# A recommendation tower in float32: where the rows of the left-over tile come from, and where a one-hot step stands in ScalarE's order

## The chip, the cores and the metric

One NeuronCore of a Trainium2 chip runs the whole program. The metric is device time in microseconds (us), from one launch. Engines are named as in the profile: PE is TensorE, DVE is VectorE, ACT is ScalarE, POOL is GpSimd, SP is SyncE.

## What is computed

For 2048 samples, 16 embedding tables give 16 values each (`ids` chooses the rows). With a second input `r_x0` of 39 features x 16 columns per sample, a compressed interaction is formed, and then three dense layers. Cut to what matters:

```python
def rec(xl, x0, w, alpha, hv):                 # xl: (B, 16, 16), x0: (B, 39, 16)
    A  = jnp.repeat(x0, 16, axis=1)
    Bm = jnp.repeat(xl, 39, axis=2).reshape(B, 16 * 39, 16)
    return jnp.einsum('bnh,bnd,nk,khd,kd->bkh', A, Bm, alpha, w, hv[..., 0])

e = jnp.stack([tbl_s[ids[:, s]] for s in range(16)], axis=1)
z = rec(e, r_x0, w, alpha, hv).reshape(B, 256)
h = jnp.maximum(jnp.concatenate([z, dense_ctx], 1) @ W_top1 + b_top1, 0)
h = jnp.maximum(h @ W_top2 + b_top2, 0)
y = h @ W_top3
```

Because of the repeat and reshape, one embedding value (table s, column d, flat number i = 16 s + d) is multiplied with one feature f of `r_x0`, or, where a run of 39 crosses a border of 256, with two. So there are 256 (value, feature) pairs, and 38 values have a second pair.

## The kernel before

**Tiles.** Everything lies with pairs on partitions and samples along the free axis. Three tiles of pairs: the outer tile (8 tables that are looked up by one-hot matmuls, 128 rows), the inner tile (7 gathered tables, 112 rows, and the ninth looked-up table, 16 rows), and the left-over tile: the 38 second pairs, twice, once for each half of the columns h, which makes 76 rows.

**Samples.** There are 8 groups of 256 samples (`GROUPS`, `GB`), and 4 quarters of 512 (`QUARTERS`, `QB`) in which the one-hot lookups run; a quarter serves two groups.

**Per quarter.** SP loads the ids' low and high digits (`load_lows`, `load_highs`). ACT and, for the first five tables of quarter 0, DVE make one-hots (`make_onehots`). PE multiplies them with the tables in 11 steps (`look_up`), DVE masks each by the high digit (`take_rows`, L612), PE folds the masked rows (`fold_outer`, L723 to L728) into PSUM, and ACT copies them to `e_outer` (`copy_outer`, L469).

**Per group.** POOL gathers the seven tables with 14 indirect DMAs (L419) whose row numbers it takes from `idg_sb` in SBUF. PE transposes what they bring (`place_inner`, L736). ACT copies it to `e_inner` (`copy_inner`, L475). PE then spreads both tiles to the left-over rows: `spread_left` (L746, L748) multiplies `e_outer` and `e_inner` with two 0/1 matrices into the PSUM tile `left_ps`. DVE multiplies the values with four loaded units `xm` of 1 MB (`multiply`, L625) and the left-over unit `xl` with `left_ps` (`multiply_left`, L631). PE contracts the products (`contract` L759, `contract_left` L769), and runs the three dense layers of the group before (`layer1` L783 and L790, `layer2` L798, `layer3` L806).

**What sets the order.** Each engine's program is one list written by hand, and semaphores tie the lists together. On PE, a group is: `place_inner(g)`, two lookups, `layer1(g-1)`, two lookups, `spread_left(g)`, `contract(g, 0, *)`, more lookups or `fold_outer`, `contract(g, 1, 0)`, `layer2(g-1)`, `contract(g, 1, 1)`, `contract_left(g)`, `layer3(g-1)`. On DVE it is `multiply(g, 1, *)` with lookups' masks between, `multiply_left(g)`, and `multiply(g+1, 0, *)`. `multiply_left` waits for its load and for `left_spread`.

**The start of ACT's list** is `copy_outer(0)`, `make_onehots(1, 0)` (the second quarter's first five tables; it waits for the digits that `load_lows(1, 0)` brings), then the loop over the groups, which begins with `copy_inner(0)`. Ahead of it, ACT issues the loads of `dense_t`, `w1d`, `w1z` and `w2` (L507 to L510).

**POOL's list** is four memsets, the gathers of groups 0 and 1, `split_dense` (L400 to L410; it waits for the gathers of both groups and for the loads of `dense_t` and `w1d`, and splits the first layer's dense operands into two parts), and the gathers of groups 2 to 7. `layer1(0)` on PE and `load_left(1)` on SP wait for `split_dense`. SP's queue holds all big loads, in order of use; the sixth unit and later ones wait until a ring slot of `xm` is free.

Of the kernel before, what the change touches and what calls it, by code (L numbers as in the profile page):

```python
# [27 lines left out]
LOOKED_UP = [1, 3, 8, 12, 14, 15, 2, 9, 11]  # L28
GATHERED = [0, 4, 5, 6, 7, 10, 13]
NL, NG = len(LOOKED_UP), len(GATHERED)  # L30
# [30 lines left out]
def first_f(i):  # L61
    return REP * i // FLAT


def last_f(i):
    return (REP * i + REP - 1) // FLAT


def pair_tables():

    outer = [(first_f(s * D + d), s * D + d) for s in OUTER for d in range(D)]
    inner = [(first_f(s * D + d), s * D + d) for s in GATHERED + [LOOKED_UP[LAST]] for d in range(D)]
    extra = [(last_f(i), i) for i in range(FLAT) if last_f(i) != first_f(i)]
    left = extra * HH
    left = left + [(-1, -1)] * (P - len(left))
    return outer, inner, left, len(extra)


PAIRS_O, PAIRS_G, PAIRS_L, NX = pair_tables()
LROWS = NX * HH  # L80

# [46 lines left out]
def const_columns():  # L128
    at = 0
    for name, n in (("low", 1), ("minus_low", 1), ("high", 1), ("high_rest", 1), ("part", HH), ("b2", 2), ("w3", 2),  # L130
                    ("alpha", 3 * 4 * K), ("fold", 2 * 32), ("fold_rest", 4 * 32), ("fold_last", 32), ("spread_g", P),
                    ("spread_o", P), ("ident", P)):
        CONST[name] = slice(at, at + n)
        at += n
    return at
# [6 lines left out]
def shape_constants():  # L142
    c = np.zeros((P, NCONST), np.float32)
    p = np.arange(P)
    c[:, CONST["low"]] = p[:, None]
    c[:, CONST["minus_low"]] = -p[:, None]
    c[:, CONST["high"]] = p[:, None] // D
    c[:, CONST["high_rest"]] = 8 + p[:, None] % 32 // D
    hh = np.zeros((P, HH))
    hh[np.arange(LROWS), np.arange(LROWS) // NX] = 1  # L150
# [12 lines left out]
    c[:, CONST["fold_last"]] = last  # L163
    for name, pairs in (("spread_g", PAIRS_G), ("spread_o", PAIRS_O)):
        m = np.zeros((P, P))
        where = {i: r for r, (_, i) in enumerate(pairs)}
        for r, (_, i) in enumerate(PAIRS_L):
            if i in where:
                m[where[i], r] = 1
        c[:, CONST[name]] = m  # L170
    c[:, CONST["ident"]] = np.eye(P)
    return c


def dlrm_tower(nc, ids_l, ids_g, small_tables, tables, x0_main, x0_left, dense_t, w_hv, ranges, w1z, w1d, w2, consts,
               low_d, high_d, y):
    with ExitStack() as ctx:
# [60 lines left out]
        fold_rest = cc("fold_rest").rearrange("p (t c) -> p t c", t=4)  # L238
        fold_last, spread_g, spread_o = cc("fold_last"), cc("spread_g"), cc("spread_o")
        b2_sb, w3_sb = cc("b2"), cc("w3")  # L240
# [3 lines left out]
        look_ps = bank[0:2]  # L244
        outer_ps, inner_ps, left_ps, z_ps = bank[2:6]
        h1_ps = bank[6:8]
# [43 lines left out]
        inner_copied = sem("inner_copied")  # L290
        left_spread = sem("left_spread")
        product_ready = sem("product_ready")
# [134 lines left out]
        def _(act):  # L427
# [37 lines left out]
            def copy_outer(q):  # L465
                act.wait_ge(folded, q + 1)
                if q >= 2:
                    act.wait_ge(left_spread, 2 * (q - 1))
                act.activation(e_outer[:, q % 2, :], outer_ps[:, :], ACT.Copy).then_inc(outer_copied, 1)  # L469

            def copy_inner(g):
                act.wait_ge(transposed, g + 1)
                if g >= 2:
                    act.wait_ge(left_spread, g - 1)
                act.activation(e_inner[:, g % 2, :], inner_ps[:, g % 2 * GB:(g % 2 + 1) * GB], ACT.Copy).then_inc(inner_copied, 1)  # L475
# [59 lines left out]
        def _(dve):  # L535
# [147 lines left out]
        def _(pe):  # L683
# [55 lines left out]

            def spread_left(g):  # L740
                pe.wait_ge(inner_copied, g + 1)
                if g >= 1:
                    pe.wait_ge(left_ready, g)
                else:
                    pe.wait_ge(left_done, 1)
# [88 lines left out]
            for g in range(1, GROUPS):  # L834
# [85 lines left out]
```

## Time and profile before

| | |
|---|---|
| Median of 3 runs | 198.08 us (196.62, 198.08, 201.53) |
| The profiled execution | 197.04 us, its span 195.2 us |
| PE busy | 164.7 us (84%) |
| DVE busy | 132.4 us (68%) |
| POOL busy | 119.6 us (61%) |
| ACT busy | 63.6 us (33%) |
| DMA | 48.23 MB, 247 GB/s over the span |

The span is from the first to the last instruction in the trace; 1.84 us of the execution's own time lie around it. All instruction times below are counted from the span's start. A line such as L419 is a line of the kernel before. "Idle before" is how long an engine stood still ahead of an instruction, with the one that released it.

### The profile page before, as it was taken

Reading aid. Unit: us, or ns where it says so; the run is one execution under the profiler, and the core shown is the slowest. Engines: PE = TensorE matmul, PEld = TensorE weight load, DVE = VectorE, ACT = ScalarE, POOL = GpSimd, SP = SyncE. Lnnn points to the kernel's source line nnn. Section 1 sums busy time; section 2 is a strip of 40 time slices with the busy share of each in tenths; the row PEclk is TensorE's granted clock in tenths of the full one; section 3 lists DMA queues with packets and bytes.
Section 4 is the critical chain, followed back from the end, with each engine's and each line's share of the span. In section 5 each row is a group of like instructions: output and inputs, shape, how many; then the busy total and the mean of one; then the engine's idle time right before and its main releaser. Section 6 shows DMA issues by size and latency. Waiting matters only on the chain.

```text
span 195.2 us, 3309 instructions
## 1 busy us (share of the span) xinstructions
PE 164.7 (84%) x1338; PEld 103.5 (53%) x1338; DVE 132.4 (68%) x110; ACT 63.6 (33%) x109; POOL 119.6 (61%) x126
## 2 busy tenths in 40 slices
PE   0999970006999599999999999999999999999883
PEld 0762320003547346784767478565846677667661
DVE  4688788006889985599869587995986599490000
ACT  3209400079121911346127513803201320320222
POOL 8777777717987777777777777777777750000000
PEclk9999998555999889999999999999999999999999
DMA  5599999998799729996999899799939978800000
GB/s 135 137 267 388 333 212 212 263 347 342 249 331 362 242 45 412 279 376 188 368 276 348 282 305 343 240 376 268 352 85 408 284 255 316 250 5 0 0 0 2
DMA packets 14681, 48.23 MB, mean 247 GB/s; under 512 B 3436, under 2 KB 7292, under 8 KB 9868
## 3 DMA queue, kind: packets, MB, share of 16 engines
q1 hardware_dynamic: 9580, 45.19, 70.2%
q10 hardware_dynamic: 1504, 1.93, 3.7%
q0 software_dynamic: 3584, 0.92, 3.4%
q8 instruction: 10, 0.16, 0.4%
q14 instruction: 3, 0.02, 0.0%
HBM read 47.99 MB, written 0.05 MB: 246 GB/s over the span
## 4 chain that ended last, share of the span: by engine, by line
PE 68%; DMA 13%; DVE 11%; issue 4%; ACT 3%; DVEq 0%
PE bank L798 15%; PE bank L759 15%; PE bank L790 12%; DMA lows<-low_d 12%; PE bank L712 6%; PE bank L769 4%; DVE xm L625 3%; PE bank L723 3%; DVE masked L612 2%; PE bank L706 2%; PE bank L783 2%; PE bank L746 2%; PE bank L748 2%; PE bank L691 2%; PE bank L726 1%
## 5 line engine op out<-in xcount | busy, mean ns | idle before, releaser
L419 POOL DMA_INDIRECT e_all<-tbl,idg_sb x112 | 106.3, 949 | 34.0 <-issue 33.7
L625 DVE TENSOR_TENSOR xm<-xm,bank 128x2048 f32<-128x2048 f32 x32 | 72.0, 2281 | 32.8 <-ACT e_inner L475 22.7
L798 PE MATMUL bank<-h_sb,w_sb 128*128 128x256 f32 x128 | 29.8, 386 | 0.7 <-ACT h_sb L487 0.7
L712 PE MATMUL bank<-onehot,parts 128*128 128x512 f32 x72 | 27.2, 489 | 2.8 <-DVE masked L612 2.5
L790 PE MATMUL bank<-z_sb,w1z_sb 128*128 128x256 f32 x128 | 28.9, 379 | 0.0
L798 PEld LDWEIGHTS bank<-h_sb,w_sb 128*128 128x128 f32 x128 | 23.7, 190 | 6.9 <-issue 2.9
L790 PEld LDWEIGHTS bank<-z_sb,w1z_sb 128*128 128x128 f32 x128 | 23.7, 190 | 2.9
L612 DVE SCALAR_TENSOR_TENSOR masked<-highs,const,bank 128x512 f32<-128x512 uint8 x32 | 22.9, 739 | 2.4 <-PE bank L712 2.3
L447 ACT ACTIVATE distance<-lows,const 128x1024 f16<-128x1024 uint8 (+1 forms) x14 | 16.5, 1229 | 17.5 <-DMA lows<-low_d 17.5
L712 PEld LDWEIGHTS bank<-onehot,parts 128*128 128x128 f32 x72 | 13.3, 213 | 15.2 <-DVE masked L612 8.9
L487 ACT ACTIVATE h_sb<-bank 128x512 f32<-128x512 f32 x16 | 9.6, 598 | 32.1 <-PE bank L790 32.1
L495 ACT ACTIVATE h_sb<-bank,const 128x256 f32<-128x256 f32 x16 | 6.7, 470 | 39.3 <-PE bank L798 39.3
L631 DVE TENSOR_TENSOR xl<-xl,bank 76x2048 f32<-76x2048 f32 x8 | 18.2, 2279 | 0.7 <-PE bank L748 0.7
L746 PE MATMUL bank<-e_outer,const 128*76 128x256 f32 x16 | 5.8, 446 | 13.8 <-ACT e_inner L475 13.8
L759 PE MATMUL bank<-xm,coef_g 128*32 128x256 f32 x256 | 16.8, 383 | 0.0
L759 PE MATMUL bank<-xm,coef_o 128*32 128x256 f32 x256 | 16.4, 400 | 0.0
L453 ACT ACTIVATE onehot<-distance 128x1024 fp32r<-128x1024 f16 (+1 forms) x14 | 15.2, 1135 | 0.0
L691 PE MATMUL bank<-wh_sb,range_sb 16*128 16x256 f32 x18 | 8.0, 635 | 5.1 <-DVE wh_sb L551 5.1
L759 PEld LDWEIGHTS bank<-xm,coef_o 128*32 128x32 f32 x256 | 7.8, 115 | 8.3 <-issue 3.1
L759 PEld LDWEIGHTS bank<-xm,coef_g 128*32 128x32 f32 x256 | 7.3, 109 | 8.5 <-issue 5.2
L746 PEld LDWEIGHTS bank<-e_outer,const 128*76 128x76 f32 x16 | 2.5, 166 | 15.0 <-ACT e_inner L475 14.1
L706 PE MATMUL bank<-onehot,rest_rows 128*32 128x512 f32 x48 | 9.3, 676 | 0.0
(55 smaller groups left out, 124.4 us busy)
## 6 DMA issues: line engine op xcount, KB each, us to landing
xm<-x_main SPq DMA_DIRECT2D x32, 1024.0 KB, 8.6
xl<-x_left SPq DMA_DIRECT2D x8, 640.0 KB
e_all<-tbl,idg_sb POOLq DMA_INDIRECT x112
lows<-low_d SPq DMA_DIRECT2D x4, 320.0 KB, 9.2
highs<-high_d SPq DMA_DIRECT2D x4, 320.0 KB
lows<-low_d SPq DMA_DIRECT2D x4, 256.0 KB
highs<-high_d SPq DMA_DIRECT2D x4, 256.0 KB, 10.4
xm<-small_tables SPq DMA_DIRECT2D x3, 192.0 KB, 2.6
```

Source lines behind the costliest of these rows:

```text
L419: pool.indirect_dma_start(out=e_all[:, t, n * D:(n + 1) * D], out_offset=None, in_=tables[s], in_offset=bass.IndirectOffsetOnAxis(ap=idg_s ...
L447: act.activation(distance[:, first - start:first - start + count, :], lows[:, first:first + count, :], ACT.Abs, bias=minus_low_row).then_i ...
L453: act.activation(onehot[:, first:first + count, :], distance[:, first - start:first - start + count, :], ACT.Relu, scale=-1.0, bias=1.0).t ...
L612: dve.scalar_tensor_tensor(out[0:n], digits[0:n], rows[0:n], ps[0:n, :], ALU.is_equal, ALU.mult).then_inc(masked_ready, 1)
L625: dve.tensor_tensor(x, x, value.unsqueeze(1).broadcast_to([P, 8, GB]), ALU.mult).then_inc(product_ready, 1)
L631: dve.tensor_tensor(x, x, left_ps[0:LROWS, 0:GB].unsqueeze(1).broadcast_to([LROWS, LU, GB]), ALU.mult).then_inc(left_ready, 1)
L706: last = pe.matmul(ps[32 * i:32 * i + 32, :], rest_rows[:, first:first + 32], onehot[:, n, :].bitcast(F32), start=True, stop=True, skip_gr ...
L712: last = pe.matmul(ps[:, :], parts[:, c, what * P:(what + 1) * P], onehot[:, what, :], start=(c == 0), stop=(c == PARTS - 1))
L746: pe.matmul(left_ps[0:LROWS, 0:GB], spread_o[:, 0:LROWS], e_outer[:, g // 2 % 2, g % 2 * GB:(g % 2 + 1) * GB], start=True, stop=False)
L759: last = pe.matmul(z_ps[32 * c:32 * c + 32, a * GB:(a + 1) * GB], coef[:, 8 * a + 2 * c + r, :], xm[:, u % RING, 2 * c + r, :], start=(til ...
L790: last = pe.matmul(h1_ps[i][:, a * GB:(a + 1) * GB], w1z_sb[:, k, cols], z_sb[:, k, :], start=False, stop=(k == 1), skip_group_check=True)
L798: last = pe.matmul(h2_ps[:, a * GB:(a + 1) * GB], w2_sb[:, c, a * P:(a + 1) * P], h1_sb[:, c, :], start=(a == 0 and c == 0), stop=(c == N1 ...
```

## The change

The rows of the left-over tile no longer come from PE. A new SBUF tile `e_left` with four slots of 256 samples takes the place of the PSUM tile `left_ps`. After `copy_outer(q)`, ACT issues three DMAs (`spread_outer`), and after `copy_inner(g)` three more (`spread_inner`), each from every 16th partition of `e_outer` or `e_inner`, with each row written twice. The gathered tables stand in another order, and each table's columns are permuted so that the columns with a second pair come first. `spread_left` and its two constant matrices go. `multiply_left` waits for the DMAs and takes both of its operands from SBUF.

The second edit is in ACT's list: `make_onehots(1, 0)`, and the loads of `w1d`, `w1z` and `w2`, now stand behind `copy_inner(0)` and `spread_inner(0)`. PE's wait for `left_done`, which was in `spread_left(0)`, stands in the first `contract`.

```diff
-GATHERED = [0, 4, 5, 6, 7, 10, 13]
+GATHERED = [0, 5, 7, 10, 4, 6, 13]
+LEFT = [(0, 0, 0), (0, 1, 0), (1, 0, 0), (1, 1, 0), (1, 2, 4), (0, 2, 6)]
...
+        e_left = sb("e_left", [P, 4, GB])
...
             def copy_outer(q):
                 act.wait_ge(folded, q + 1)
                 if q >= 2:
-                    act.wait_ge(left_spread, 2 * (q - 1))
+                    act.wait_ge(outer_left[q % 2], 48 * (q // 2))
                 act.activation(e_outer[:, q % 2, :], outer_ps[:, :], ACT.Copy).then_inc(outer_copied, 1)
+            def spread_outer(q):
+                act.wait_ge(outer_copied, q + 1)
+                if q >= 2:
+                    act.wait_ge(left_ready, 2 * q - 2)
+                for b, (t, j, n) in enumerate(LEFT):
+                    if t == 0:
+                        rows = e_outer[16 * n + j:P:16, q % 2, :].unsqueeze(1).broadcast_to([8 - n, HH, QB])
+                        act.dma_start(e_left[LEFT_AT[b]:LEFT_AT[b] + (8 - n) * HH, 2 * q % 4:2 * q % 4 + 2, :].rearrange("p g b -> p (g b)"),
+                                      rows).then_inc(outer_left[q % 2], 16)
+            def spread_inner(g):
+                act.wait_ge(inner_copied, g + 1)
+                if g >= 4:
+                    act.wait_ge(left_ready, g - 3)
+                for b, (t, j, n) in enumerate(LEFT):
+                    if t == 1:
+                        rows = e_inner[16 * n + j:P:16, g % 2, :].unsqueeze(1).broadcast_to([8 - n, HH, GB])
+                        act.dma_start(e_left[LEFT_AT[b]:LEFT_AT[b] + (8 - n) * HH, g % 4, :], rows).then_inc(inner_left[g % 2], 16)
...
-            act.dma_start(w1d_raw[:, :], w1d).then_inc(dense_in, 16)
-            act.dma_start(w1z_sb[:, :, :], w1z.rearrange("(a p) n -> p a n", p=P)).then_inc(mlp_in, 16)
-            act.dma_start(w2_sb[:, :, :], w2.rearrange("(a p) n -> p a n", p=P)).then_inc(mlp_in, 16)
             copy_outer(0)
-            make_onehots(1, 0)
+            spread_outer(0)
             for g in range(GROUPS):
                 copy_inner(g)
+                spread_inner(g)
+                if g == 0:
+                    act.dma_start(w1d_raw[:, :], w1d).then_inc(dense_in, 16)
+                    act.dma_start(w1z_sb[:, :, :], w1z.rearrange("(a p) n -> p a n", p=P)).then_inc(mlp_in, 16)
+                    act.dma_start(w2_sb[:, :, :], w2.rearrange("(a p) n -> p a n", p=P)).then_inc(mlp_in, 16)
+                    make_onehots(1, 0)
...
                 if g % 2 == 1 and g < GROUPS - 1:
                     copy_outer(g // 2 + 1)
+                    spread_outer(g // 2 + 1)
...
             def multiply_left(g):
                 dve.wait_ge(xl_in[g % 2], 16 * (g // 2 + 1))
-                dve.wait_ge(left_spread, g + 1)
+                dve.wait_ge(outer_left[g // 2 % 2], 48 * (g // 4 + 1))
+                dve.wait_ge(inner_left[g % 2], 48 * (g // 2 + 1))
                 x = xl[0:LROWS, g % 2, :, :]
-                dve.tensor_tensor(x, x, left_ps[0:LROWS, 0:GB].unsqueeze(1).broadcast_to([LROWS, LU, GB]),
+                dve.tensor_tensor(x, x, e_left[0:LROWS, g % 4, :].unsqueeze(1).broadcast_to([LROWS, LU, GB]),
                                   ALU.mult).then_inc(left_ready, 1)
...
-            def spread_left(g):
-                pe.wait_ge(inner_copied, g + 1)
...
-                pe.matmul(left_ps[0:LROWS, 0:GB], spread_o[:, 0:LROWS], e_outer[:, g // 2 % 2, g % 2 * GB:(g % 2 + 1) * GB],
-                          start=True, stop=False)
-                pe.matmul(left_ps[0:LROWS, 0:GB], spread_g[:, 0:LROWS], e_inner[:, g % 2, :],
-                          start=False, stop=True).then_inc(left_spread, 1)
```

## Rows read from the trace of the kernel before

**Rows 1.** Waits in total: engine, line, what it waited for, us, times, longest us.
```profile
DVE xm L625 <- ACT e_inner L475: 22.7, 6, 11.3
```

**Rows 2.** Chain that ended last, the spread of group 7: start us, us, what.
```profile
172.84 0.43 PE bank L746 x2
173.27 0.43 PE bank L748 x2
```

**Rows 3.** Timeline of ACT: start us, us, line, operation, count, idle before.
```profile
29.07 0.60 ACT L469 ACTIVATE e_outer<-bank 128x512 f32<-128x512 f32 x1 [7.43 <-PE bank L728]
40.26 2.61 ACT L447 ACTIVATE distance<-lows,const 128x1536 f16<-128x1536 uint8 x2 [10.58 <-DMA lows<-low_d]
...
45.09 0.36 ACT L475 ACTIVATE e_inner<-bank 128x256 f32<-128x256 f32 x1
...
157.02 0.60 ACT L487 ACTIVATE h_sb<-bank 128x512 f32<-128x512 f32 x1 [2.28 <-PE bank L790]
```

**Rows 4.** Timeline of PE: transposes of groups 0, 1, 7 and what follows.
```profile
31.23 0.43 PE L736 MATMUL bank<-const,e_all 128*112 128x128 f32 x2 [2.21 <-DMA e_all<-tbl,idg_sb]
...
57.18 0.38 PE L736 MATMUL bank<-const,e_all 128*112 128x128 f32 x2
...
167.97 0.43 PE L736 MATMUL bank<-const,e_all 128*112 128x128 f32 x2
168.65 0.74 PE L783 MATMUL bank<-dense_sb,w1d_sb 128*128 128x256 f32 x4 [0.24 <-ACT y_sb L500]
```

**Rows 5.** Timeline of POOL.
```profile
7.01 1.06 POOL L419 DMA_INDIRECT e_all<-tbl,idg_sb  x1 [0.30 <-issue]
...
13.36 1.21 POOL L419 DMA_INDIRECT e_all<-tbl,idg_sb  x1 [0.30 <-issue]
...
44.92 0.61 POOL L400 CAST w1d_sb<-w1d_raw 128x512 fp32r<-128x512 f32 x1 [5.38 <-DMA e_all<-tbl,idg_sb]
...
55.14 0.98 POOL L419 DMA_INDIRECT e_all<-tbl,idg_sb  x1 [0.27 <-POOL dense_sb L410]
...
158.80 0.94 POOL L419 DMA_INDIRECT e_all<-tbl,idg_sb  x1 [0.30 <-issue]
```

**Rows 6.** DMA queues, 160 to 161 us, then 161 to 168 us: packets, MB, share.
```profile
q0 software_dynamic: 37, 0.01, 12.5%
...
q1 hardware_dynamic: 319, 2.36, 90.4%
```

**Rows 7.** Timeline of the queues of ACT and SP.
```profile
20.95 0.44 ACTq L508 DMA_DIRECT2D w1d_raw<-w1d  x1
...
29.02 7.94 SPq L339 DMA_DIRECT2D highs<-high_d  x1
...
148.22 13.60 SPq L353 DMA_DIRECT2D xm<-x_main  x4
```

**Rows 8.** DMA issues: queue, count, KB each, median us from issue to landing.
```profile
xl<-dense_t ACTq DMA_DIRECT2D x4, 128.0 KB, 8.6
...
w1d_raw<-w1d ACTq DMA_DIRECT2D x1, 256.0 KB, 16.1
```

**Rows 9.** The multiply of the left-over tile, in DVE's timeline.
```profile
52.33 2.28 DVE L631 TENSOR_TENSOR xl<-xl,bank 76x2048 f32<-76x2048 f32 x1
```

**Rows 10.** All gathers: duration ns min/median/max, first and last start us.
```profile
L419 POOL DMA_INDIRECT e_all<-tbl,idg_sb x112: 940/944/1207, 4.4 to 158.8; - x112
```

**Rows 11.** Timeline of DVE, two short stretches near 7 and 13 us.
```profile
6.71 0.55 DVE L547 TENSOR_TENSOR parts<-xm,parts 128x384 fp32r<-128x384 f32 x1
...
13.28 0.48 DVE L592 TENSOR_SCALAR onehot<-lows,const 128x512 fp32r<-128x512 uint8 x1
```

**Rows 12.** Busy us in stretches: PE, PEld, DVE, ACT, POOL, then granted PE clock, DMA share, GB/s.
```profile
29.00:32.30 3.30, 0.45 (x5) 0.19 (x2) 2.52 (x2) 0.60 (x1) 2.44 (x3) 1.00 0.93 207
32.30:45.50 13.20, 0.00 (x0) 0.00 (x0) 1.96 (x1) 5.24 (x6) 6.24 (x7) 0.50 1.05 302
45.50:49.40 3.90, 3.89 (x24) 1.82 (x28) 3.85 (x2) 3.90 (x4) 3.67 (x4) 0.50 0.71 277
```

More of the change, by code:

```diff
@@ L66, in last_f, with crossing, left_first @@
     return (REP * i + REP - 1) // FLAT
-def pair_tables():
[L71 to L80, printed above, removed]
+def crossing(s):
+    return [d for d in range(D) if last_f(s * D + d) != first_f(s * D + d)]
+COLUMNS = [crossing(s) + [d for d in range(D) if d not in crossing(s)] for s in range(S)]
+TILES = [OUTER, GATHERED + [LOOKED_UP[LAST]]]
+LEFT = [(0, 0, 0), (0, 1, 0), (1, 0, 0), (1, 1, 0), (1, 2, 4), (0, 2, 6)]
+def left_first():
+    at, firsts = 0, []
+    for _, _, n in LEFT:
+        firsts.append(at)
+        at += (8 - n) * HH
+    return firsts, at
+LEFT_AT, LROWS = left_first()
+def pair_tables():
+    outer, inner = [[(first_f(s * D + d), s * D + d) for s in tables for d in COLUMNS[s]] for tables in TILES]
+    left = []
+    for t, j, first in LEFT:
+        for s in TILES[t][first:]:
+            i = s * D + crossing(s)[j]
+            left += [(last_f(i), i)] * HH
+    assert len(left) == LROWS and len(set(left)) == sum(len(crossing(s)) for s in range(S))
+    return outer, inner, left + [(-1, -1)] * (P - LROWS)
+PAIRS_O, PAIRS_G, PAIRS_L = pair_tables()
 TILE_ORDER = [0, 2, 1]
@@ L130, in const_columns @@
     for name, n in (("low", 1), ("minus_low", 1), ("high", 1), ("high_rest", 1), ("part", HH), ("b2", 2), ("w3", 2),
-                    ("alpha", 3 * 4 * K), ("fold", 2 * 32), ("fold_rest", 4 * 32), ("fold_last", 32), ("spread_g", P),
-                    ("spread_o", P), ("ident", P)):
+                    ("alpha", 3 * 4 * K), ("fold", 2 * 32), ("fold_rest", 4 * 32), ("fold_last", 32), ("ident", P)):
         CONST[name] = slice(at, at + n)
@@ L149, in shape_constants @@
     hh = np.zeros((P, HH))
-    hh[np.arange(LROWS), np.arange(LROWS) // NX] = 1
+    hh[np.arange(LROWS), np.arange(LROWS) % HH] = 1
     c[:, CONST["part"]] = hh
@@ L163, in shape_constants @@
     c[:, CONST["fold_last"]] = last
[L164 to L170, printed above, removed]
     c[:, CONST["ident"]] = np.eye(P)
@@ L238, in dlrm_tower @@
         fold_rest = cc("fold_rest").rearrange("p (t c) -> p t c", t=4)
-        fold_last, spread_g, spread_o = cc("fold_last"), cc("spread_g"), cc("spread_o")
+        fold_last = cc("fold_last")
         b2_sb, w3_sb = cc("b2"), cc("w3")
@@ L244, in dlrm_tower @@
         look_ps = bank[0:2]
-        outer_ps, inner_ps, left_ps, z_ps = bank[2:6]
+        outer_ps, inner_ps = bank[2:4]
+        z_ps = bank[5]
         h1_ps = bank[6:8]
@@ L290, in dlrm_tower @@
         inner_copied = sem("inner_copied")
-        left_spread = sem("left_spread")
+        outer_left = [sem(f"outer_left{i}") for i in range(2)]
+        inner_left = [sem(f"inner_left{i}") for i in range(2)]
         product_ready = sem("product_ready")
@@ L473, in copy_inner @@
                 if g >= 2:
-                    act.wait_ge(left_spread, g - 1)
+                    act.wait_ge(inner_left[g % 2], 48 * (g // 2))
                 act.activation(e_inner[:, g % 2, :], inner_ps[:, g % 2 * GB:(g % 2 + 1) * GB], ACT.Copy).then_inc(inner_copied, 1)
@@ L738, in place_inner @@
                 last.then_inc(transposed, 1)
-            def spread_left(g):
-                pe.wait_ge(inner_copied, g + 1)
[L742 to L745, printed above, removed]
-                pe.matmul(left_ps[0:LROWS, 0:GB], spread_o[:, 0:LROWS], e_outer[:, g // 2 % 2, g % 2 * GB:(g % 2 + 1) * GB],
-                          start=True, stop=False)
-                pe.matmul(left_ps[0:LROWS, 0:GB], spread_g[:, 0:LROWS], e_inner[:, g % 2, :],
-                          start=False, stop=True).then_inc(left_spread, 1)
             def contract(g, tile, a):
                 u = main_unit(g, tile, a)
+                if u == 0:
+                    pe.wait_ge(left_done, 1)
                 if u == 2:
@@ L821, in _ @@
             place_inner(0)
-            spread_left(0)
             contract(0, 0, 0)
@@ L845, in _ @@
                     look_up(q, first + 3)
-                spread_left(g)
                 if more and g % 2 == 1:
@@ L882 @@
     row = _np.arange(LOADED)
-    part = _np.minimum(row // NX, HH - 1)
+    part = row % HH
     left = x0[_np.array([f for f, _ in PAIRS_L[:LOADED]])].reshape(LOADED, LU, HH, GROUPS, GB)[row, :, part]
-    small = [rows_to(flat(tables[f"tbl_{s}"]), 10 * P).reshape(10, P, D).transpose(1, 0, 2) for s in LOOKED_UP]
+    by_column = {s: flat(flat(tables[f"tbl_{s}"])[:, COLUMNS[s]]) for s in range(S)}
+    small = [rows_to(by_column[s], 10 * P).reshape(10, P, D).transpose(1, 0, 2) for s in LOOKED_UP]
     small = [t[:, 0:8].reshape(P, P) for t in small] + [small[n][:, 8:10].reshape(P, 2 * D) for n in REST]
@@ L899 @@
         "ids_g": flat(ids[:, GATHERED].reshape(B // P, P, NG).transpose(1, 0, 2)),
-        **{f"tbl_{s}": flat(tables[f"tbl_{s}"]) for s in GATHERED},
+        **{f"tbl_{s}": by_column[s] for s in GATHERED},
         "small_tables": _np.concatenate(small, 1),
```

## The prediction

> **What bounds the kernel now.** I read the table of waits first. The largest wait of a computing engine is DVE's for `e_inner`, which ACT writes at L475: 22.7 us in all, 11.3 at once [rows 1]. ACT's timeline shows why. `copy_outer(0)` ended at 29.67, then ACT stood in `make_onehots(1, 0)` for 10.58 us until quarter 1's digits landed at 40.26, and only at 45.09 came `copy_inner(0)`, although PE had transposed its data at 31.66 [rows 3, 4]. From about 58 us on the chain of work that ended last is PE work nearly without a gap, such as [rows 2]. So PE, busy for 84% of the span, bounds the steady part.
>
> The second thing to read is how close the next bound is. POOL issues 112 gathers. From 55.14 to 159.74 it does nothing else: 84 gathers, one each 1.25 us (0.94 and 0.30 of issue), 17.5 us per group of 14 [rows 5]. The last ones landed at about 161.0: queue 0 has 37 packets between 160 and 161 and no line of its own from 161 to 168, where queue 1 has 319 [rows 6]. PE takes group 7 at 167.97 [rows 4]. So POOL is only 167.97 - 161.0 = 7.0 us ahead of PE. That is the most that any saving on PE before group 7 can bring, and any delay of POOL over 7.0 us comes out at the end.
>
> **The change part by part.**
>
> *PE's spread matmuls.* Each group loses 0.87 us warm (two pairs of 0.43, rounded) [rows 2]. Over groups 1 to 6 that only brings PE sooner to a gather. The one of group 7 lies behind the last gather and counts: -0.87.
>
> *The copy of `e_inner` no longer behind the one-hots.* `spread_outer(0)` issues three DMAs at about 0.45 us each (a load's issue on ACT took 0.44 [rows 7]), so `copy_inner(0)` runs at about 32 instead of 45.09. DVE's two multiplies of the inner tile and PE's contractions move into the gap. What is late next is quarter 1's lookup: its digits still land near 40.2, its one-hots take until about 45 [rows 3], and the lookups with their masks still stand ahead of group 1's transposes. Those stood at 57.18 [rows 4]; I put them at 52.7, that is 50.2 to 57.2 in the chain (6.9 us of lookups, masks and left-over work) begun at about 44.2 to 46 and partly at the low clock. Behind them `layer1(0)` needs `split_dense`, which ends at 54.87 [rows 5]. So the gain at the front is 4 to 5 us, and it is a gain on PE before the gathers, thus inside the 7.0 us.
>
> *`w1d`, `w1z`, `w2` issued later.* `w1d` moves from 20.95 to about 34. POOL needs it at 44.92 [rows 5]. It took 16.1 us to land, but behind four loads of `dense_t`, which took 8.6 each [rows 8]. With 8.6 it lands at 42.6 and costs nothing, the gathers of group 1 being later; with 16.1 it would land at 50.1 and cost POOL 5.2. I take 0, by the row of a load with nothing of its queue ahead.
>
> *36 new DMAs on ACT,* three after each of the 8 + 4 copies, 1.35 us of ACT each time. Between `copy_inner(6)` and `relu1` at 157.02 ACT stood 2.28 us [rows 3]; 1.35 fit into it. The copies are 40 rows of 1 KB or 36 of 2 KB. I let them land in 2 to 9 us (the small loads in the full queue took 8.6 [rows 8]); in the last groups the left-over product is read by PE over 5 us after DVE makes it, so nothing waits on them.
>
> *`multiply_left` with both operands in SBUF.* This is the term that I think decides. The multiply should last its 2.28 us as before [rows 9]. But look at which gathers were slow. The median of the 112 is 0.944, the longest 1.207 [rows 10]. The one at 7.01 took 1.06, and DVE's subtraction L547, with both inputs in SBUF, ran until 6.71 + 0.55 = 7.26. The one at 13.36 took 1.21, and DVE's one-hot L592 ran until 13.28 + 0.48 = 13.76 [rows 5, 11]. Both fit one rule to 0.01 us: a gather reads something 0.13 us after it starts, and if such a DVE operation is running it waits for its end (7.26 - 7.14 = 0.12; 13.76 - 13.49 = 0.27). DVE's operations with one input in PSUM, which fill the whole steady part, delay none. The new `multiply_left` belongs to the first kind, and it lasts 2.28 us, longer than the 1.25 us between gathers. So each one hits exactly one gather: the first read falls on average 0.62 us into it, and POOL loses 2.28 - 0.62 = 1.66 us (bounds 2.28 - 1.25 = 1.03 and 2.28). `multiply_left(1)` to `(6)` lie ahead of the last gather: 6 x 1.66 = 10.0 us. `multiply_left(0)` comes near 47 us, during `split_dense`; either it goes between two of POOL's operations and delays `split_dense` by up to 2.28, or it waits itself. I take 2.2 on POOL (bounds 0 and 2.28).
>
> The Trainium skill, page "SBUF — State Buffer", section "Who interferes with whom", says the same: a DVE instruction with two SBUF inputs contends with a GpSimd instruction that reads SBUF, and not with one that only writes it. By that rule the trace agrees: L547 did not lengthen the gather before, in which it began after the read. The same section notes that tensor_tensor was not seen to stall DMA in one probe; by that sentence alone the sum would be that of rival 1.
>
> *The end.* POOL's last gathers land at 161.0 + 10.0 + 2.2 = 173.2, and PE, which would be there at about 168 or sooner, waits: 173.2 - 167.97 = +5.2 against before. Behind it: -0.87 for the spread and -0.24 for the wait on `y_sb`, which is over by then [rows 4]. The clock: PE stood mostly still from 29.0 to 32.3 and was granted 0.50 (1.2 GHz) right after, and it stayed there for the first 3.9 us of work [rows 12]. PE now stands about 5 us ahead of group 7; 3.9 us at half rate cost up to 1.9. Between 0 and 1.9 I take 1.0. Sum: 5.2 - 0.87 - 0.24 + 1.0 = +5.1, span 200.3.
>
> Its own time would be 200.3 + 1.84 = 202.1. The median of the three runs is 1.04 above the profiled execution, and the runs lie up to 4.5 above it; I say 202.5.
>
> **The rivals.**
>
> *1. The gathers are not held up (the other side: faster).* For it: the delay by a two-SBUF operation with float data rests on one gather and 0.12 us; a long operation might let the read in. Then POOL ends as before, PE waits for it at 161.0, and the span is 195.2 - 7.0 - 0.87 - 0.24 = 187.1, a time of 188.9. If the landings take 5.4 us as for group 1 [rows 5] instead of 1.3, 193.0. I put this case at 190. It decides from a point that can be named: up to a total delay of 8 us on POOL the kernel is not slower.
>
> *2. ACT's DMA issues are held up by SP's full queue.* SP's issues stood 7.94 us at 29.02 and 13.60 us at 148.22 [rows 7]; nothing in the trace shows an ACT issue at such a time. If ACT waits with them, `relu1` of group 6 comes at about 161.8 instead of 157.0 (+4.8), and that of group 5 similarly (+6). Without the port delay PE comes to group 7 at 160.7 + 10.8 = 171.5: span 171.5 + 26.1 = 197.6, time 199.4. With the port delay most of it is hidden behind POOL.
>
> *3. The gain at the front goes through to the end.* Against it is the 7.0 us that POOL is ahead: the front and seven spreads come to 4.5 + 6.1 = 10.6 us, more than that. It would need a faster POOL, for which nothing speaks. I fold it into rival 1.
>
> **How the numbers follow.** The port delay: 0.68. Rival 1: 0.22. Rival 2 alone: 0.10. Within the first, the ends are: six delays of 1.03 and none at group 0, no clock loss, 161.0 + 6.2 + 26.1 = 193.3, time 195.1; and six of 2.28 and 2.28, with 1.9 for the clock, 161.0 + 16.0 + 26.1 + 1.9 = 205.0, time 206.8. So this case alone is 195 to 206. To leave out no more than 2 in 10 the range also takes the upper part of rival 1: 191 to 206. What this kernel's runs can tell from no change is about 2%, 194.1 to 202.0. The forecast lies just above it, so the port case is slower 0.62, the same 0.35, faster 0.03; rival 1 is faster 0.9; rival 2 the same. Together: faster 0.22, same 0.33, slower 0.45.
>
> **What would show it.** In the profile after, `e_inner` of group 0 at about 32 us. In POOL's timeline one gather of 2.0 to 3.2 us under each `multiply_left`, the others at 0.94, and the last gather's end at 170 to 172 instead of 159.74. PE's L736 waiting for `e_all`, by some 5 us in group 7. L746 and L748 gone. I am wrong if the gathers all stay at 0.94 (rival 1), or if ACT's issues last microseconds (rival 2), or if `w1d` lands after 45.

## The result and the profile after

The changed kernel is slower. Its median is 207.33 us over 10 runs (204.1 to 208.51), that of the kernel before 197.27 us (196.02 to 201.53, 10 runs); the ratio is 1.043, 95% interval 1.0368 to 1.0492. The profiled execution took 207.63 us, its span 205.8 us, 10.6 us more than before. It is one of the slower ones (the faster half took 204.1 to 207.14 us, and the ratio comes to 8.5 us), so about 2 us of what is added up below belong to this execution.

Where it went is plain in POOL's timeline of the changed kernel. Columns as in [rows 5]; L439 is the gather, L677 `multiply_left`, L782 PE's transpose of the gathered values. From 56 us on these six gathers and no others last longer than 1 us (one belongs to group 2, two to group 4, one to group 5, two to group 7):

```profile
45.92 0.61 POOL L420 CAST w1d_sb<-w1d_raw 128x512 fp32r<-128x512 f32 x1 [6.33 <-DMA w1d_raw<-w1d]
...
56.09 0.98 POOL L439 DMA_INDIRECT e_all<-tbl,idg_sb  x1 [0.27 <-POOL dense_sb L430]
...
64.87 2.76 POOL L439 DMA_INDIRECT e_all<-tbl,idg_sb  x1 [0.30 <-issue]
67.94 0.94 POOL L439 DMA_INDIRECT e_all<-tbl,idg_sb  x1 [0.30 <-issue]
...
92.97 2.02 POOL L439 DMA_INDIRECT e_all<-tbl,idg_sb  x1 [0.30 <-issue]
...
110.30 2.78 POOL L439 DMA_INDIRECT e_all<-tbl,idg_sb  x1 [0.30 <-issue]
...
129.65 2.19 POOL L439 DMA_INDIRECT e_all<-tbl,idg_sb  x1 [0.31 <-issue]
...
149.65 2.22 POOL L439 DMA_INDIRECT e_all<-tbl,idg_sb  x1 [0.30 <-issue]
...
167.18 3.05 POOL L439 DMA_INDIRECT e_all<-tbl,idg_sb  x1 [0.30 <-issue]
```

DVE's timeline in the same trace, `multiply_left(1)` to `(6)`:

```profile
64.53 2.28 DVE L677 TENSOR_TENSOR xl<-xl,e_left 76x2048 f32<-76x2048 f32 x1
...
91.88 2.28 DVE L677 TENSOR_TENSOR xl<-xl,e_left 76x2048 f32<-76x2048 f32 x1
...
109.98 2.28 DVE L677 TENSOR_TENSOR xl<-xl,e_left 76x2048 f32<-76x2048 f32 x1
...
128.73 2.29 DVE L677 TENSOR_TENSOR xl<-xl,e_left 76x2048 f32<-76x2048 f32 x1 [0.36 <-DMA e_left<-e_inner]
...
148.77 2.28 DVE L677 TENSOR_TENSOR xl<-xl,e_left 76x2048 f32<-76x2048 f32 x1
...
167.12 2.29 DVE L677 TENSOR_TENSOR xl<-xl,e_left 76x2048 f32<-76x2048 f32 x1 [2.60 <-DMA e_left<-e_inner]
```

Lay the two side by side. Each time the gather that starts while `multiply_left` runs is the long one, and it is longer by the time from 0.13 us after its start to the end of the multiply: 64.53 + 2.28 - 65.00 = 1.81, measured 2.76 - 0.95 = 1.81; for the other five 1.06, 1.83, 1.24, 1.27, 2.10 against 1.07, 1.83, 1.24, 1.27, 2.10. Together 9.3 us.

PE's timeline of the changed kernel shows what that does. It answers to [rows 4].

```profile
49.93 0.38 PE L782 MATMUL bank<-const,e_all 128*112 128x128 f32 x2
...
82.70 0.68 PE L782 MATMUL bank<-const,e_all 128*112 128x128 f32 x2 [7.83 <-DMA e_all<-tbl,idg_sb]
...
177.40 0.68 PE L782 MATMUL bank<-const,e_all 128*112 128x128 f32 x2 [5.03 <-DMA e_all<-tbl,idg_sb]
177.72 1.20 PE L820 MATMUL bank<-dense_sb,w1d_sb 128*128 128x256 f32 x4
178.72 5.60 PE L827 MATMUL bank<-z_sb,w1z_sb 128*128 128x256 f32 x16
```

Group 1 comes at 49.93 instead of 57.18: the front did get faster, by 7.2 us. Then PE stands 7.8 us for group 2's gathers, 1.9 us for group 5's (at 138.53) and 5.0 us for group 7's. And the last gather ended on POOL at 167.18 + 3.05 = 170.23, yet PE got its data at 177.40: the landing took 7.2 us instead of 1.3 before [rows 5, 6].

The clock, by the view of stretches (columns as in [rows 12]), in the two waits and behind them:

```profile
75.00:82.70 7.70, 0.00 (x1) 0.01 (x1) 0.00 (x0) 0.43 (x2) 5.82 (x7) 0.63 1.02 287
82.70:87.00 4.30, 4.30 (x13) 3.65 (x14) 3.10 (x3) 0.38 (x1) 3.14 (x4) 0.50 0.64 223
172.40:177.40 5.00, 0.01 (x1) 0.01 (x1) 1.41 (x1) 0.52 (x2) 0.00 (x0) 0.85 0.43 97
177.40:182.70 5.30, 5.30 (x16) 4.49 (x17) 4.10 (x2) 0.71 (x2) 0.00 (x0) 0.50 0.03 8
```

After each wait PE works at the granted clock 0.50 (1.2 GHz). Behind the last one `layer1(6)` runs from 177.72 to 184.32, 6.6 us, where it took 4.2 before (168.65 to 172.84 [rows 4, 2]): 2.4 us. The sum: POOL 0.95 late because `w1d` landed late, 9.3 from six gathers, 0.2 from the others (median 0.947 instead of 0.944), 5.9 from the landing, which makes 16.4; PE was 7.0 behind the gathers before, which leaves 9.4 (177.40 - 167.97); behind it 2.4 for the clock, less 0.87 and 0.24, makes 10.7 against the 10.6 measured.

### The profile page after: what moved, and what is told of

The parts are those of the page before. It is cut to its first block, busy times and chain, and to the rows that moved or that the text cites. A ratio compares the mean times of both kernels' runs of the same rounds, so it can differ in the third digit from the quotient of the medians.

```text
span 205.8 us, 3280 instructions
## 1 busy us (share of the span) xinstructions
PE 166.4 (81%) x1306; PEld 104.4 (51%) x1306; DVE 132.8 (65%) x110; ACT 64.2 (31%) x109; POOL 129.1 (63%) x126
## 4 chain that ended last, share of the span: by engine, by line
POOL 46%; PE 19%; issue 14%; DMA 11%; DVE 4%; ACTq 2%; ACT 2%; POOLq 1%; DVEq 0%
POOL e_all L439 41%; DMA w1d_raw<-w1d 5%; DMA e_all<-tbl,idg_sb 5%; PE bank L827 4%; PE bank L835 4%; PE bank L758 4%; POOL dense_sb L430 2%; PE bank L796 2%; PE bank L752 1%; PE bank L737 1%; POOL w1d_sb L428 1%; ACTq L499 1%; DMA idl_sb<-ids_l 1%; PE bank L769 1%; POOL dense_sb L422 1%
## 5 line engine op out<-in xcount | busy, mean ns | idle before, releaser
L439 POOL DMA_INDIRECT e_all<-tbl,idg_sb x112 | 115.9, 1034 | 34.0 <-issue 33.7
L758 PE MATMUL bank<-onehot,parts 128*128 128x512 f32 x72 | 28.6, 513 | 6.5 <-ACT onehot L473 4.7
L827 PE MATMUL bank<-z_sb,w1z_sb 128*128 128x256 f32 x128 | 33.3, 419 | 0.0
L827 PEld LDWEIGHTS bank<-z_sb,w1z_sb 128*128 128x128 f32 x128 | 27.1, 217 | 4.1
L758 PEld LDWEIGHTS bank<-onehot,parts 128*128 128x128 f32 x72 | 14.5, 229 | 19.4 <-issue 9.6
L677 DVE TENSOR_TENSOR xl<-xl,e_left 76x2048 f32<-76x2048 f32 x8 | 18.3, 2282 | 3.0 <-DMA e_left<-e_inner 3.0
L467 ACT ACTIVATE distance<-lows,const 128x1024 f16<-128x1024 uint8 (+1 forms) x14 | 16.5, 1231 | 11.2 <-DMA lows<-low_d 11.2
L796 PE MATMUL bank<-xm,coef_g 128*32 128x256 f32 x256 | 18.4, 413 | 0.0
L782 PE MATMUL bank<-const,e_all 128*112 128x128 f32 x16 | 4.1, 348 | 17.2 <-DMA e_all<-tbl,idg_sb 17.2
L796 PE MATMUL bank<-xm,coef_o 128*32 128x256 f32 x256 | 17.1, 408 | 0.7 <-DVE xm L670 0.4
L782 PEld LDWEIGHTS bank<-const,e_all 128*112 128x112 f32 x16 | 1.8, 155 | 19.1 <-DMA e_all<-tbl,idg_sb 18.7
L820 PE MATMUL bank<-dense_sb,w1d_sb 128*128 128x256 f32 x32 | 6.6, 336 | 4.8 <-POOL dense_sb L430 3.9
## 6 DMA issues: line engine op xcount, KB each, us to landing
xm<-x_main SPq DMA_DIRECT2D x32, 1024.0 KB, 10.2
```

The source lines that it names most:

```text
L439: pool.indirect_dma_start(out=e_all[:, t, n * D:(n + 1) * D], out_offset=None, in_=tables[s], in_offset=bass.IndirectOffsetOnAxis(ap=idg_s ...
L467: act.activation(distance[:, first - start:first - start + count, :], lows[:, first:first + count, :], ACT.Abs, bias=minus_low_row).then_i ...
L677: dve.tensor_tensor(x, x, e_left[0:LROWS, g % 4, :].unsqueeze(1).broadcast_to([LROWS, LU, GB]), ALU.mult).then_inc(left_ready, 1)
L758: last = pe.matmul(ps[:, :], parts[:, c, what * P:(what + 1) * P], onehot[:, what, :], start=(c == 0), stop=(c == PARTS - 1))
L796: last = pe.matmul(z_ps[32 * c:32 * c + 32, a * GB:(a + 1) * GB], coef[:, 8 * a + 2 * c + r, :], xm[:, u % RING, 2 * c + r, :], start=(til ...
L827: last = pe.matmul(h1_ps[i][:, a * GB:(a + 1) * GB], w1z_sb[:, k, cols], z_sb[:, k, :], start=False, stop=(k == 1), skip_group_check=True)
```

## The experiments

My theory had two parts by now: the port delay, as predicted, and landings that grow because PE's earlier front frees ring slots, whose loads then lie in front of a group's last gathers. The rivals were that the order and the landings alone cost the time, and that the row copies by DMA do.

**Experiment 1: the order alone.** On the kernel before:

```diff
-            act.dma_start(w1d_raw...); act.dma_start(w1z_sb...); act.dma_start(w2_sb...)
             copy_outer(0)
-            make_onehots(1, 0)
             for g in range(GROUPS):
                 copy_inner(g)
+                if g == 0:
+                    act.dma_start(w1d_raw...); act.dma_start(w1z_sb...); act.dma_start(w2_sb...)
+                    make_onehots(1, 0)
```

> The kernel before with the second edit alone: the loads of w1d, w1z, w2 and the one-hots of quarter 1 behind the first copy of e_inner; PE still spreads the left-over rows, so multiply_left keeps an operand in PSUM. Port theory (a DVE multiply with both operands in SBUF holds up a gather until it ends): no gather after 50 us lasts over 1.0 us, the last one is issued at about 160.7 (159.7 and the 1.0 that w1d came late in the changed kernel); span 189 to 194, faster than before. Rival (the changed kernel is slow because PE's earlier front releases loads that fall on the gathers, and w1d lands late): the landings of the last gathers grow to 7 us here too, PE takes group 7 at about 168, and nothing is gained: span 194 to 196.

Measured: ratio 1.0052 (1.0005 to 1.0100), no gain and no loss to speak of. No gather behind 44 us is long. From PE's and POOL's timelines of this kernel:

```profile
50.05 0.38 PE L737 MATMUL bank<-const,e_all 128*112 128x128 f32 x2
...
80.42 0.68 PE L737 MATMUL bank<-const,e_all 128*112 128x128 f32 x2 [6.30 <-DMA e_all<-tbl,idg_sb]
```

```profile
71.28 0.94 POOL L419 DMA_INDIRECT e_all<-tbl,idg_sb  x1 [0.30 <-issue]
...
158.69 0.94 POOL L419 DMA_INDIRECT e_all<-tbl,idg_sb  x1 [0.30 <-issue]
```

So the port theory holds where it speaks (POOL is not delayed: last gather at 158.69), but its span of 189 to 194 was a miss, and the rival's 194 to 196 was right (195.8), though not at the place that it named: PE did not wait for the last gathers, but for group 2's. The 7 us won at group 1 stood still 6.3 us at group 2: its last gather ended at 72.22 and landed at 80.4, 8.2 us later. From there PE takes 88.2 us to group 7 (86.9 before; the granted clock was 0.66 from 80.4 to 84.6), and comes to it at 168.6, as before.

**Experiment 2: the copies alone.** The changed kernel with the loads and `make_onehots(1, 0)` back in their old places:

```diff
+            act.dma_start(w1d_raw...); act.dma_start(w1z_sb...); act.dma_start(w2_sb...)
             copy_outer(0)
             spread_outer(0)
+            make_onehots(1, 0)
             for g in range(GROUPS):
                 copy_inner(g)
                 spread_inner(g)
-                if g == 0:
-                    ...
```

> The changed kernel with the second edit undone: copies by DMA and multiply_left from SBUF, but loads and one-hots in the old order. Port theory: six gathers of 2.0 to 3.2 us, one under each of multiply_left(1) to (6), the last gather issued at about 170 as in the changed kernel; span 198 to 205. Rival (order and landings cost the time): the front is as before, so the landings are 1.3 to 5 us; span near 195.

Measured: ratio 1.048 (1.036 to 1.060), span 203.8: all of the loss without the order, as the port theory had it. Seven gathers were long and not six, 11.5 us in all, the first of them under `multiply_left(0)`. The last ended at 171.47, and PE had it at 176.30: a landing of 4.8 us, with the old order. And it shows the other half of the conflict, in DVE's and POOL's timelines of this kernel:

```profile
52.66 4.46 DVE L676 TENSOR_TENSOR xl<-xl,e_left 76x2048 f32<-76x2048 f32 x1 [2.67 <-DMA e_left<-e_inner]
```

```profile
50.45 4.52 POOL L430 TENSOR_TENSOR dense_sb<-xl,dense_sb 64x2048 fp32r<-64x2048 f32 x1
55.24 2.73 POOL L439 DMA_INDIRECT e_all<-tbl,idg_sb  x1 [0.27 <-POOL dense_sb L430]
```

`multiply_left(0)` met POOL's own subtraction, waited until it ended at 54.97, then ran its 2.2 us, and held up the next gather in turn (2.73).

**Experiment 3: `multiply_left` in four pieces.**

```diff
-                x = xl[0:LROWS, g % 2, :, :]
-                dve.tensor_tensor(x, x, e_left[...].broadcast_to([LROWS, LU, GB]), ALU.mult).then_inc(left_ready, 1)
+                for u in range(0, LU, 2):
+                    x = xl[0:LROWS, g % 2, u:u + 2, :]
+                    last = dve.tensor_tensor(x, x, e_left[...].broadcast_to([LROWS, 2, GB]), ALU.mult)
+                last.then_inc(left_ready, 1)
```

> The changed kernel with multiply_left as four instructions of 512 elements instead of one of 2048; nothing else. Port theory: a gather's read waits only for the end of the one instruction that runs, 0.6 us long, and the next read is 1.25 us on: at most 0.6 us and on average about 0.3 us on each of some gathers, 6 x 0.3 to 0.6 = 2 to 4 us in all instead of 9.4. The last gather is issued at 163 to 165, span 198 to 201. If the port were held over a whole chain of DVE instructions, or if the length of the gathers had another cause, the gathers would stay at 2.0 to 3.0 us and the span at 202 to 206.

Measured: ratio 0.9926 (0.9871 to 0.9981), thus 5% below the changed kernel with the same work. The gathers, by the view of one tile (ns, min/median/max), here and in the changed kernel:

```profile
L439 POOL DMA_INDIRECT e_all<-tbl,idg_sb x112: 940/944/1319, 4.4 to 160.8; - x112
```

```profile
L439 POOL DMA_INDIRECT e_all<-tbl,idg_sb x112: 943/947/3054, 4.4 to 167.2; - x112
```

The longest gather fell from 3.05 to 1.32 us, and the last one is issued at 160.8. A gather waits for the one DVE instruction that runs, not for the chain. I had expected a rest of 2 to 4 us and a span of 198 to 201; POOL's excess from group 2 on was 1.1, on five gathers, and the median of 196.31 means a span of about 194.5. At `multiply_left(0)` the same cut has a price, in DVE's timeline:

```profile
45.84 10.50 DVE L678 TENSOR_TENSOR xl<-xl,e_left 76x512 f32<-76x512 f32 x4
```

Four pieces that need 2.3 us took 10.5: they stood among POOL's casts and subtractions from 45.64 to 55.79. Group 1 came at 61.07 instead of 49.93, and from there on PE's own work kept it behind the gathers: it waited for none. A version with the pieces but without that wait was not tried.

**Experiment 4: one operand in PSUM again.** ACT copies the finished rows to the bank that `left_ps` had:

```diff
+            def copy_left(g):
+                act.wait_ge(outer_left[g // 2 % 2], 48 * (g // 4 + 1))
+                act.wait_ge(inner_left[g % 2], 48 * (g // 2 + 1))
...
+                act.activation(left_ps[0:LROWS, 0:GB], e_left[0:LROWS, g % 4, :], ACT.Copy).then_inc(left_copied, 1)
...
-                dve.tensor_tensor(x, x, e_left[0:LROWS, g % 4, :]...
+                dve.tensor_tensor(x, x, left_ps[0:LROWS, 0:GB]...
```

> The changed kernel with one ACT copy per group of e_left (76 x 256) into the PSUM bank that left_ps had, and multiply_left reading it there: copies by DMA as in the changed kernel, but one operand in PSUM. Port theory: no long gather at all after 50 us, the last one issued at about 160.7, span 189 to 196 as for the order alone. If the DMAs of the left-over rows cost the time (their packets beside the gathers' in the 16 queues): span 200 or more, with gathers at 0.94.

Measured: ratio 0.989 (0.977 to 1.000), median 194.05 us. In the view of the tile the longest gather is the one at 13 us that was there before:

```profile
L440 POOL DMA_INDIRECT e_all<-tbl,idg_sb x112: 940/944/1202, 4.4 to 160.2; - x112
```

All the row copies are still there. They are not what costs, and against this kernel the second SBUF operand costs the changed one 5.5% (1.043 / 0.989 by the ratios). Group 2's gathers still landed late: the last ended at 73.71, and PE had it at 81.44, after a wait of 6.3 us.

**Experiments 5 and 6: the landings.** The loads of `xm` from the seventh unit on are cut to a quarter, in the changed kernel (5) and in the kernel of experiment 1 (6). The left-over units (640 KB) and the digits keep their size. Each kernel ran once.

```diff
-                sp.dma_start(xm[...], x0_main[g, tile, a]).then_inc(xm_in[u % RING], 16)
+                n = UNIT if u < RING else UNIT // 4
+                sp.dma_start(xm[...][:, 0:n], x0_main[g, tile, a][:, 0:n]).then_inc(xm_in[u % RING], 16)
```

> The changed kernel with each load of a 1 MB unit from the seventh on cut to a quarter of its columns (the other three quarters are left out, so those products are not the reference's); instructions on every engine are the same. Theory of the landings (the last gathers of a group queue behind the units whose ring slots PE has just freed: 7.5 us for group 2, 7.1 us for group 7 in the changed kernel): they fall to 1.3 to 2.5 us, with the port delay of about 9 us on POOL unchanged. Group 2 at PE at 76 to 78 instead of 82.7, group 7 at 171.5 to 173 instead of 177.4, span 199 to 202. If the landings have another cause (the row-copy DMAs, or the stretched last gather itself), they stay at about 7 us.

> The order alone (experiment 1) with the same cut of the loads. There PE came to group 1 at 50.05, 7 us sooner than before, and then stood 6.3 us for group 2's gathers, which landed at 80.4 although the last was issued at 72.2. Theory of the landings: group 2 now comes at 74 to 75.5 and the rest is PE work as before, 87.5 to 88 us to group 7: group 7 at 162 to 163.5, span 189 to 191. If not: group 2 stays near 80 and the span at 195.

POOL and PE in experiment 5:

```profile
170.47 0.94 POOL L440 DMA_INDIRECT e_all<-tbl,idg_sb  x1 [0.30 <-issue]
```

```profile
172.83 0.67 PE L783 MATMUL bank<-const,e_all 128*112 128x128 f32 x2 [4.08 <-DMA e_all<-tbl,idg_sb]
```

The last gather ends at 171.41 and is at PE 1.4 us later, instead of 7.2. In experiment 6 group 2's last gather ends at 72.3 and PE has it at 75.50, 3.2 us later, instead of 8.2:

```profile
75.50 0.43 PE L738 MATMUL bank<-const,e_all 128*112 128x128 f32 x2 [0.91 <-DMA e_all<-tbl,idg_sb]
```

So at group 7 the landing was the 1 MB loads' doing: with them cut it is 1.4 us. Elsewhere the cut explains only a part, and three of my numbers were misses. In experiment 5 group 2 came at 80.5 (76 to 78 expected): the gather chain began 1.4 us later still, and the landing took 4.0 us, where I had expected at most 2.5. Group 3's gathers took 5.3 us to land in experiment 5 and 5.1 in experiment 6, and PE waited 1.6 and 2.2 us for them. In experiment 6 group 7 thus came at 166.2 and the span was 193.4 (189 to 191 expected): group 3 came 19.4 us after group 2 (17.1 and the wait of 2.2), and group 4 20.8 after group 3, with a granted clock of 0.56 in the first 3.9 us behind that wait. SP's queue had not become quiet: in each microsecond from 88 to 92 of experiment 6 its share of the DMA engines' time was, by the profile, 84 to 108%. Whether the loads that were not cut cause the rest was not tried.

**Experiment 7: the second SBUF operand alone.** The kernel before; PE spreads; ACT copies `left_ps` into SBUF, and `multiply_left` reads it there.

```diff
+            def copy_left(g):
+                act.wait_ge(left_spread, g + 1)
...
+                act.activation(e_left[0:LROWS, g % 2, :], left_ps[0:LROWS, 0:GB], ACT.Copy).then_inc(left_copied, 1)
...
-                dve.tensor_tensor(x, x, left_ps[0:LROWS, 0:GB]...
+                dve.tensor_tensor(x, x, e_left[0:LROWS, g % 2, :]...
```

> The kernel before, with one ACT copy per group of left_ps (76 x 256) into SBUF and multiply_left reading it there: PE's spread, the order and all loads as before. It costs the port delay by itself, with no DMA copy of rows. Port theory: six gathers of 2.0 to 3.2 us, last gather issued at 169 to 171 instead of 159.7 (a seventh delay, or a wait of DVE for GpSimd, near 52 us), landing 2 to 7 us later, span 198 to 204. Rival (the copies by DMA are what costs): span 195 to 197.

Measured: ratio 1.049 (1.041 to 1.056), span 205.4 (198 to 204 expected). No DMA was added and the order is the old one; the place of one operand costs all that the change lost. Seven gathers were long, 10.2 us in all, as `multiply_left(0)` hit one too. The landing took 5.6 us (170.27 to 175.86) and 4.8 in experiment 2, both with the old order. So a long landing does not need the faster front, as I had put it above. By these two it is enough that the port delays the gathers until they fall behind PE.

```profile
L421 POOL DMA_INDIRECT e_all<-tbl,idg_sb x112: 940/944/3028, 4.4 to 169.3; - x112
```

**Experiment 8: GpSimd only gathers.** On experiment 4, `split_dense` leaves POOL: ACT makes the two casts, DVE the three subtractions, and `w1d` is loaded early again.

```diff
-                if g == 1:
-                    split_dense()
...
+                    act.wait_ge(dense_in, 64)
+                    act.activation(dense_sb[:, :], dense_raw, ACT.Copy).then_inc(dense_high, 1)
                     make_onehots(1, 0)
+                    act.wait_ge(w1d_in, 16)
+                    act.activation(w1d_sb[:, :], w1d_raw[:, :], ACT.Copy).then_inc(dense_high, 1)
```

> Experiment 4 (row copies by DMA, new order, one operand in PSUM), and GpSimd's split of the dense operands moved away: two casts on ACT, three subtractions on DVE, w1d loaded early again. GpSimd then only gathers, from 4.35 on without a stop, the last issued at about 145, 15 us or more ahead of PE. If the gathers are what holds the kernel: no wait for e_all on PE after group 1, layer1(0) starts at about 52 instead of 56, and PE's own work remains, 50 + 21 + 84 us to group 7 at about 155 to 158: span 181 to 186. If PE is bound elsewhere, 190 or more.

Measured: ratio 0.972 (0.968 to 0.977), median 192.38 us, faster than both kernels. The last gather is issued at 145.01, as expected, and PE waits for no gather after group 0. But the span is 191.1 and not 181 to 186, because the front has another bound behind this one (below). The first subtraction on DVE, with two SBUF inputs, ran from 37.89 to 40.18 and itself stretched the gather issued at 38.59 to 2.41 us: by the rule 37.89 + 2.29 - 38.72 = 1.46 us, measured 1.47. Nothing waited for that gather.

```profile
60.90 1.23 PE L825 MATMUL bank<-dense_sb,w1d_sb 128*128 128x256 f32 x4 [6.17 <-DMA w_sb<-w]
...
80.19 0.43 PE L787 MATMUL bank<-const,e_all 128*112 128x128 f32 x2
```

**Experiments 9 and 10.** In 9, `w1z` is loaded early too and `w2` has a semaphore of its own, which only `layer2(0)` waits for. In 10, PE's spread matmuls stand in place of the copies by DMA and ACT.

```diff
-            pe.wait_ge(mlp_in, 32)
+            pe.wait_ge(mlp_in, 16)
...
             def layer2(m):
+                if m == 0:
+                    pe.wait_ge(w2_in, 16)
```

> Experiment 8 with w1z loaded early again, behind w1d, and w2 on a semaphore of its own that only layer2(0) waits for. In experiment 8 PE stood 6.2 us at layer1(0), until 60.9, for w2. If that wait is the bound of the front, layer1(0) starts at 55 to 56, group 2 comes at 74 to 76 instead of 80.2, group 7 at 159 to 161 instead of 164.8, span 185 to 187. If the early loads delay the digits of quarter 1 as before, the front starts 2 us later and the span is 188 to 190.

> Experiment 9 with PE's spread matmuls in place of the row copies by DMA and the ACT copy into PSUM: what the first edit itself is worth once the port and GpSimd are out of the way. PE has 0.87 us more in each of eight groups. If PE bounds every group, span 6 us over experiment 9 (191 to 193). In the groups in which the lookups wait for DVE's masks (groups 3 and 6 took 19.2 and 19.4 us with and without the spread) nothing is lost: then 3 to 4 us over experiment 9 (188.5 to 190.5).

Measured: 0.9715 (0.9647 to 0.9783) for 9, 0.9876 (0.9812 to 0.9941) for 10. Experiment 9 took the wait at `layer1(0)` away (it began at 54.85) and gained nothing: the span of 191.4 lies outside both of my ranges. PE stood behind it for DVE's masks, and DVE for units of `xm` that had not landed.

```profile
61.89 1.38 PE L764 MATMUL bank<-onehot,parts 128*128 128x512 f32 x4 [2.85 <-DVE masked L652]
66.48 1.22 PE L764 MATMUL bank<-onehot,parts 128*128 128x512 f32 x2 [3.21 <-DVE masked L652]
67.63 3.57 PE L802 MATMUL bank<-xm,coef_o 128*32 128x256 f32 x32
```

```profile
58.88 2.29 DVE L665 TENSOR_TENSOR xm<-xm,bank 128x2048 f32<-128x2048 f32 x1 [0.69 <-DMA xm<-x_main]
...
63.48 2.29 DVE L665 TENSOR_TENSOR xm<-xm,bank 128x2048 f32<-128x2048 f32 x1 [1.00 <-DMA xm<-x_main]
```

Group 2 came at 80.3 as in 8. Of the 6.1 us that PE waited, DVE's waits for loads are 1.7; the rest is DVE's own multiplies ahead of the masks. And behind the second wait the granted clock was 0.51, so that the contraction at 67.63 took 3.57 us and not 1.93 as in experiment 8. So the front has several bounds close behind each other, and which of them decides was not tried.

Between 9 and 10 lie 2.4 us of median (192.67, 195.10), less than the 3 to 4 or 6 that I had expected. From group 2 to group 7 PE took 84.7 us in 9 and 86.9 us in 10. Groups 3 and 5 took 19.2 and 19.7 against 19.2 and 19.2, so there the removed spread gave nothing; the other three gave 0.85 us each, and group 7 another 0.9. But in its profiled execution kernel 10 came to group 2 at 77.77, 2.5 us sooner, so that the spans of the two profiled executions (191.4, 191.9) differ by 0.5 only. Without the port the first edit is thus worth about 3 us from group 2 on, by what PE no longer does. What it costs at the front, and in how many executions, is not shown.

## Why the prediction was right, and where it was not

- *The front.* `copy_inner(0)` ran at 32.40, as worked out. Group 1 came at 49.93; I had 52.7. The gain was 7.2 us and not 4 to 5, and none of it came out at the end, as forecast.
- *The port delay,* the deciding term: 9.3 us on six gathers, predicted 6 x 1.66 = 10.0. The rule from two short rows of the trace (0.13 us after the start, until the end of the DVE operation) held to 0.01 us in all six, and experiments 2, 3, 4 and 7 show it from four sides. This part of the mechanism was right before the result was known.
- *`multiply_left(0)`.* I had 2.2 us on POOL. It began at 43.67, before `split_dense`, and cost nothing; in experiment 2, where it came at 52.66, both effects that I had named took place.
- *`w1d`.* I took 0, and it cost 0.95: POOL waited 6.33 us for it. The landing took 11.2 us (issued at 34.75, POOL started at 45.92), between the 8.6 and the 16.1 of [rows 8].
- *POOL's end* was thus 170.2 and not 171.9 (173.2 less the landing of 1.3).
- *The step that failed* is "POOL's last gathers land at 161.0 + 10.0 + 2.2": it carried the landing of 1.3 us over unchanged. It was 7.2 us. That is a mis-sized term of 5.9 us; experiment 5, where it is 1.4, shows in one run that the 1 MB loads cause it. I had looked at what the loads wait for, and not at what they collide with once PE runs in front of the gathers. A landing of 5.4 us even stood in [rows 5], and rival 1 reckons with it; the port case does not.
- *The clock.* 2.4 us instead of the 1.0 that I took from between 0 and 1.9: the stretch at 0.50 behind the wait was over 5 us long, and not 3.9.
- Sum: predicted +5.1 us of span, measured +10.6: -1.7 on POOL, +5.9 on the landing, +1.4 on the clock. By the ratio the time is 1.043 x 197.27 = 205.8 us, at the upper end of my range of 191 to 206; the median of 207.33 is above it. 202.5 was too low, the sign was right. That 205.8 lies inside is in part luck: the upper end was built from six delays of 2.28 us (they were 1.55 on average) and a seventh at group 0 (there was none), and not from the long landing.
- *Rival 1* (the gathers are not held up) falls with experiments 3, 4 and 7. *Rival 2* (ACT's issues stand with SP's full queue) falls by the queues' timeline of the changed kernel, where three ACT issues take 1.9 us, and three more 1.8, during SP's long ones. Each took 0.60 and not 0.45, the longest of all 36 took 1.18. *Rival 3* (the gain at the front goes through) falls by experiment 1, ratio 1.0052.

```profile
153.20 1.91 ACTq L499 DMA_DIRECT2D e_left<-e_outer  x3
...
159.97 1.81 ACTq L510 DMA_DIRECT2D e_left<-e_inner  x3
...
153.43 12.72 SPq L373 DMA_DIRECT2D xm<-x_main  x4
```

- Three slips in the working, none of which decides: the port case's upper end was 206.8 and I wrote 206; the chances come to 0.42 slower and 0.36 the same, not 0.45 and 0.33; and rival 2's start at 160.7 has no source (161.0 is the time from which PE could go on).
- *The row copies.* I had nothing waiting on them; DVE waited 0.36 and 2.60 us, and the second wait set which gather was hit (below).

- Experiment 1 also corrects rival 1: even with POOL on time, a faster front gains nothing here. I had worked out 187.1 us of span from the lead at group 7 alone; but at group 2 the gathers landed at 80.4, and PE had come there at 81.08 in the kernel before, so only 0.7 us of the 7.1 could be had.

## What to carry to other kernels

When an operand moves from PSUM to SBUF, look at what runs on GpSimd meanwhile: here a DVE multiply with both inputs in SBUF stopped each gather that started under it until it ended, at no cost that DVE's own rows would show. Where it can't be avoided, short instructions help (four pieces cost the gathers 1.1 us instead of 9.3), but not next to GpSimd's own tensor operations; an operand in PSUM took the delay away altogether. And before a stage is brought forward, count how far ahead the next producer is, and with the landings that hold when the freed loads start sooner: the lead read from the old trace was too long here.

## What the runs showed that I had not expected

- The landing of an indirect gather of 128 rows of 64 bytes was 1.3 us in one place and 8.2 us in another of nearly the same program. What differed was how busy SP's queue kept the DMA engines in that time. In the kernel before its share of their time was 31% from 159 to 160 us and 2% from 160 to 161, where the last gather landed in 1.3 us; in experiment 1, from 72 to 80 us, it was 83 to 113% in each microsecond. So the 1.3 us of [rows 6] was read at a quiet moment.
- The conflict goes both ways: GpSimd's own subtraction and casts stopped a DVE instruction with two SBUF inputs for 2.3 us (experiment 2), and four short ones for 8 us in all (experiment 3).
- The changed kernel's last delay was the dearest, and by a chance of the order: `multiply_left(6)` waited 2.60 us for its row copy, began at 167.12, and so met the very last gather, at 167.18.
